# A four-layer graph network on one core: tiles ordered by block size, preparation rearranged, last layer rewritten

## The diff under test

Four parts. (1) In the survey, tiles are numbered so that blocks with the fewest tiles come first (the block that ends at the last edge stays last); this takes a comparison of all 50 x 50 block sizes. The table also gets the order of the blocks, which nothing else reads. (2) Destinations are loaded first, and the 49 counts over the destinations are split: 24 on ACT by a sum of signs, 25 on DVE. (3) In `tables`, the table is stored after the edge gathers can start; the keys and transposes come in the middle of the 62 groups; nodes are scaled by ACT (3 groups of 5 blocks) and DVE (7 groups) in four buffers; masks are made within layer 0's walk (`make_masks`, the statements of before) and stored from ACT's queue (`store_masks`). (4) The end of layer 3 is unrolled with deeper buffers: h and x come in five pieces each, the copies on GpSimd go (it adds h to x instead), the sigmoid becomes a tanh of half the argument one activation over 256 columns does both functions, one matmul of 256 columns replaces two of 128, and the output is written in five pieces within the loop.

```diff
+                sp.dma_start(dsti[:, :], dst.rearrange("(p c) -> p c", p=EP)).then_inc(dst_in, 16)
                 sp.dma_start(here[:, :], dst[0:E - 1].rearrange("(p c) -> p c", p=CP)).then_inc(pairs_in, 16)
                 sp.dma_start(there[:, :], dst[1:E].rearrange("(p c) -> p c", p=CP)).then_inc(pairs_in, 16)
-                sp.dma_start(dsti[:, :], dst.rearrange("(p c) -> p c", p=EP)).then_inc(dst_in, 16)
+                sp.wait_ge(dst_in, 16)
...
-                sp.wait_ge(rows_made, 1)
-                sp.dma_start(view(g.rows_d.tensor, 0, [[1, P], [P, TB]]), cuti[:, :],
-                             allow_slow_non_contiguous=True).then_inc(out, 16)
-                sp.dma_start(view(g.rows_d.tensor, TA, [[1, P], [P, TB]]), wini[:, :],
-                             allow_slow_non_contiguous=True).then_inc(out, 16)
-                sp.wait_ge(out, 32)
-                sp.dma_start(g.rows[:, :], g.rows_d).then_inc(out, 16)
-                sp.wait_ge(out, 48)
...
+                act.wait_ge(digits, 1)
+                for w in range(1, HALF):
+                    if w >= 3:
+                        act.wait_ge(signed, w - 2)
+                    nc.scalar.activation(junks[:, w % 2, :], digit[:, :], ACT.Sign, bias=edge[:, w:w + 1],
+                                         accum_out=below[:, w:w + 1]).then_inc(signed, 1)
...
+                dve.wait_ge(dst_in, 16)
+                c.step(nc.vector.tensor_scalar(part[:, :], dsti[:, :], 7, None, ALU.arith_shift_right))
+                nc.vector.tensor_copy(digit[:, :], part[:, :]).then_inc(digits, 1)
+                dve.wait_ge(digits, 1)
+                for w in range(HALF, NW):
+                    c.step(nc.vector.tensor_scalar(junk[:, :], digit[:, :], float(w), None, ALU.is_lt, ALU.add,
+                                                   accum_out=below[:, w:w + 1]))
...
-                dve.wait_ge(dst_in, 16)
-                c.step(nc.vector.tensor_scalar(part[:, :], dsti[:, :], 7, None, ALU.arith_shift_right))
-                c.step(nc.vector.tensor_copy(digit[:, :], part[:, :]))
-                for w in range(1, NW):
-                    c.step(nc.vector.tensor_scalar(junk[:, :], digit[:, :], float(w), None, ALU.is_lt, ALU.add,
-                                                   accum_out=below[:, w:w + 1]))
-                nc.vector.engine_nop().then_inc(counted, 1)
+                dve.wait_ge(signed, HALF - 1)
+                nc.vector.tensor_scalar(below[:, 1:HALF], below[:, 1:HALF], -0.5, 0.5 * EC, ALU.mult, ALU.add) \
+                    .then_inc(counted, 1)
...
-                c.step(nc.vector.tensor_tensor_scan(upto[:, :], g.ones[:, 0:NW], ntile[:, :], 0.0,
-                                                    ALU.mult, ALU.add))
-
-                c.step(nc.vector.tensor_tensor(tmp[:, :], upto[:, :], ntile[:, :], ALU.subtract))
-                c.step(nc.vector.scalar_tensor_tensor(base[:, :], tmp[:, :], -128.0, first[:, 0:NW],
+                c.step(nc.vector.tensor_scalar(final[:, :], first[:, 1:NW + 1], float(E), None, ALU.is_ge))
+                c.step(nc.vector.scalar_tensor_tensor(final[:, :], first[:, 0:NW], float(E), final[:, :],
+                                                      ALU.is_lt, ALU.mult))
+                c.step(nc.vector.scalar_tensor_tensor(size[:, :], final[:, :], float(TA), ntile[:, :], ALU.mult, ALU.add))
+                c.step(nc.vector.scalar_tensor_tensor(size[:, :], size[:, :], float(P), g.iota[:, 0:NW], ALU.mult, ALU.add))
+                c.step(nc.vector.tensor_tensor(ahead[:, :, :], size[:, :].unsqueeze(1).broadcast_to([P, NW, NW]),
+                                               size[:, :].unsqueeze(2).broadcast_to([P, NW, NW]), ALU.is_lt))
+                c.step(nc.vector.tensor_tensor(pairs[:, :, :], ahead[:, :, :],
+                                               ntile[:, :].unsqueeze(1).broadcast_to([P, NW, NW]), ALU.mult))
+                c.step(nc.vector.tensor_reduce(begin[:, :], pairs[:, :, :], X, ALU.add))
+                c.step(nc.vector.tensor_reduce(tmp[:, :], ahead[:, :, :], X, ALU.add))
...
+                c.step(nc.vector.scalar_tensor_tensor(base[:, :], begin[:, :], -128.0, first[:, 0:NW],
                                                       ALU.mult, ALU.add))
...
-                c.step(nc.vector.tensor_tensor(each[:, :, :], upto[:, :].unsqueeze(1).broadcast_to([P, TB, NW]), tiles,
+                c.step(nc.vector.tensor_tensor(each[:, :, :], begin[:, :].unsqueeze(1).broadcast_to([P, TB, NW]), tiles,
...
+                c.step(nc.vector.tensor_tensor(past[:, :, :], end[:, :].unsqueeze(1).broadcast_to([P, TB, NW]), tiles,
+                                               ALU.is_le))
+                c.step(nc.vector.tensor_tensor(each[:, :, :], each[:, :, :], past[:, :, :], ALU.subtract))
...
+    EVEN, LAY = 24, 30
...
-                for k in range(K):
-                    sp.wait_ge(sent, 5 * (k + 1))
-                    sp.dma_start(g.node_d[k * 5 * P:(k + 1) * 5 * P, :].rearrange("(w p) f -> p w f", p=P),
-                                 hn[:, k % 2, :, :]).then_inc(hn_out[k % 2], 16)
...
+                sp.wait_ge(out, 48)
+                sp.dma_start(g.rows[:, :], g.rows_d).then_inc(out, 16)
+                sp.wait_ge(out, 64)
                 sp.wait_ge(keyed, 1)
...
-                for b in range(2):
-                    sp.wait_ge(hn_out[b], 16 * (K // 2))
-                sp.wait_ge(masked, 1)
-                for k in range(2):
-                    sp.dma_start(view(g.ends_d.tensor, k * TA, [[1, P], [P, TB]]), ends[:, k, :],
-                                 allow_slow_non_contiguous=True).then_inc(ends_out, 16)
-                for b in range(TB):
-                    n = min(P, T - b * P)
-                    sp.dma_start(view(g.mask_d.tensor, b * P * HS * 4 * P, [[HS * 4 * P, n], [4 * P, HS], [1, 4 * P]]),
-                                 mask[0:n, b, :, :].rearrange("p k e -> p (k e)").unsqueeze(1)
-                                 .broadcast_to([n, HS, 4 * P])).then_inc(g.masks_out, 16)
...
+                    if LAY < i <= LAY + B8:
+                        b = i - LAY - 1
+                        if b == 0:
+                            pe.wait_ge(laid, 1)
+                        if b >= 2:
+                            pe.wait_ge(taken, b - 1)
+                        for k in range(3):
+                            t = nc.tensor.transpose(pt[b % 2][:, k * P:(k + 1) * P], rawf[:, b, k, :], g.ident[:, :])
+                        t.then_inc(turned, 1)
...
+                    if i == LAY:
+                        dve.wait_ge(got[1], 16 * B8)
+                        dl, keep = rawf[:, :, 1, :], ok[:, :, :]
...
+                dve.wait_ge(normed, NW)
+                for k in range(K):
+                    if k not in BY_ACT:
+                        if turn_of[k]:
+                            dve.wait_ge(hn_out[slot[k]], 16 * turn_of[k])
+                        nc.vector.tensor_tensor(
+                            hn[:, slot[k], :, :], g.h[:, 5 * k * D:5 * (k + 1) * D].rearrange("p (w f) -> p w f", f=D),
+                            nsrc[:, 5 * k:5 * (k + 1)].unsqueeze(2).broadcast_to([P, 5, D]), ALU.mult).then_inc(sent_d, 1)
...
+def make_masks(nc, g, dve, c):
...
+def store_masks(g, act):
+
+    act.wait_ge(g.masked, 1)
...
                 for q in range(R // G):
                     make_sel_and_add(q * G, q % 2, first=q < 2, adds=q > 0)
+                    if attr is not None and q == 1:
+                        make_masks(nc, g, dve, Chain(dve, sem(name + "_dv")))
...
             def _(act):
                 act.sem_inc(added, 2 * G + 1)
+                if attr is not None:
+                    store_masks(g, act)
...
-                    sp.dma_start(g.xh[:, :], g.stash_d).then_inc(fetched, 16)
+                    def fetch(k, start, landed):
+                        cols = slice(start + k * W * D, start + (k + 1) * W * D)
+                        sp.dma_start(g.xh[:, cols], g.stash_d[:, cols]).then_inc(landed, 16)
...
+                    fetch(0, 0, x_in[0])
+                    for k in range(1, K):
+                        fetch(k, NP, h_in[k])
+                        fetch(k, 0, x_in[k])
+                    for k in range(K):
+                        v0, v1 = k * W, min((k + 1) * W, LASTW)
+                        sp.wait_ge(summed, (k + 1) * W)
+                        sp.dma_start(out[v0 * P:v1 * P, :].rearrange("(w p) f -> p w f", p=P),
+                                     g.x[:, v0 * D:v1 * D].rearrange("p (w f) -> p w f", f=D)).then_inc(sent, 16)
+                    sp.dma_start(out[LASTW * P:N, :], g.x[0:REST, LASTW * D:(LASTW + 1) * D]).then_inc(sent, 16)
...
-                            nc.gpsimd.tensor_copy(zc[:, j, :], acc[:, bass.ds(v * AW, D)]).then_inc(copied, 1)
-                            nc.gpsimd.tensor_copy(hc[:, j, :], g.h[:, bass.ds(v * D, D)]).then_inc(copied, 1)
+                    for k in range(K):
```

(142 more changed lines are left out.)

272 lines of the change are left out of this document (130 added, 142 removed).

## The program it belongs to

```python
for layer in (L0, L1, L2, L3):
    h = jnp.maximum(_layernorm(x, axis=-1), 0.0)
    x = x + layer(h)      # L0 conv with edge features, L1 8-head attention + FFN + batchnorm,
                          # L2 two relational convs (8 edge types), L3 2-head attention, gated
# the end of L3:
x3 = agg + nodes @ Wskip + bskip                    # agg: attention sums over the edges
gate = jax.nn.sigmoid(jnp.concatenate([nodes, x3], axis=-1) @ Wgate)
fuse = jnp.tanh(x3 @ Wfuse)
return gate * fuse + (1.0 - gate) * nodes
```

## Where the time went without the edit

| what | value |
|---|---|
| time, median of 3 runs | 7038.53 us (7037.12 to 7042.94) |
| the profiled execution, its time | 7044.47 us |
| the profiled execution, its span | 7042.7 us |
| mean granted TensorE clock | 0.686 of full speed |
| busy, share of the span | PE 73%, PEld 53%, DVE 57%, ACT 14%, POOL 60% |
| DMA | 738.57 MB, mean 105 GB/s |

### Its profile

The page is one execution under the profiler, slowest core; times in us unless marked ns, Lnnn a source line. Parts: engine busy times, 40 slices in busy tenths (PEclk is TensorE's granted clock), DMA queues, the critical chain, the costliest instruction groups (busy, mean ns, idle before and its releaser), DMA issues. The chain is left out here.

```text
span 7042.7 us, 102801 instructions
## 1 busy us (share of the span) xinstructions
PE 5115.6 (73%) x22362; PEld 3712.7 (53%) x22362; DVE 4008.9 (57%) x11541; ACT 1018.7 (14%) x3021; POOL 4196.6 (60%) x4433
## 2 busy tenths in 40 slices
PE   3599999757777765597777778866666557777765
PEld 3487888636666654244444444444434346666655
DVE  7555555657777763246666663344444447776753
ACT  3100000331211111151000001100000121111116
POOL 1477777357777741004777773277777557777741
PEclk9656565777777775788677777855555567776766
DMA  1433333234444450045444444222222434444440
GB/s 44 119 104 105 104 105 105 77 118 131 133 136 131 135 123 17 0 202 189 131 130 128 130 131 107 107 53 53 52 52 53 74 119 135 133 134 133 133 111 18
DMA packets 408458, 738.57 MB, mean 105 GB/s; under 512 B 96410, under 2 KB 263155, under 8 KB 401124
## 3 DMA queue, kind: packets, MB, share of 16 engines
q0 software_dynamic: 173824, 438.05, 23.8%
q1 hardware_dynamic: 234260, 296.10, 12.4%
HBM read 614.99 MB, written 120.01 MB: 104 GB/s over the span
## 5 line engine op out<-in xcount | busy, mean ns | idle before, releaser
L1125 POOL DMA_INDIRECT xh<-pair_d,src_i x1664 | 1664.0, 1000 | 508.6 <-issue 498.5
L1813 POOL DMA_INDIRECT l2e_rows<-msg_d,msg_i x832 | 803.5, 966 | 759.0 <-ACTq L1807 505.6
L620 POOL DMA_INDIRECT l2f_rows<-msg_d,msg_i x832 | 786.9, 946 | 487.3 <-ACTq L614 233.9
L653 PE MATMUL l0e_ps<-l0e_rows,l0e_sel 128*128 128x256 f32 x1664 | 925.4, 657 | 91.4 <-DMA l0e_rows<-in_edge_attr_dram 48.3
L620 POOL DMA_INDIRECT l0e_rows<-node_d,src_i x832 | 788.6, 948 | 313.2 <-issue 233.3
L653 PE MATMUL l2f_ps<-l2f_rows,l2f_sel 128*128 128x128 f32 x1664 | 638.8, 487 | 419.6 <-DVE xh L687 218.1
L1847 PE MATMUL l2e_ps<-l2e_rows,l2e_sel 128*128 128x256 f32 x1664 | 711.9, 558 | 244.9 <-DMA l2e_rows<-msg_d,msg_i 196.3
L653 PEld LDWEIGHTS l2f_ps<-l2f_rows,l2f_sel 128*128 128x128 f32 x1664 | 416.6, 311 | 642.3 <-DVE xh L687 328.2
L1847 PEld LDWEIGHTS l2e_ps<-l2e_rows,l2e_sel 128*128 128x128 f32 x1664 | 378.0, 263 | 530.4 <-DVE l_acc L1888 242.0
L687 DVE TENSOR_TENSOR early_acc<-early_acc,l0e_ps 128x264 f32 x832 | 357.3, 429 | 413.8 <-PE l0e_ps L655 410.2
L655 PEld LDWEIGHTS l0e_ps<-l0e_of_rel,l0e_sel 128*128 128x128 f32 x1664 | 520.5, 313 | 132.5
(11 more groups left out here) (423 smaller groups left out, 7918.1 us busy)
## 6 DMA issues: line engine op xcount, KB each, us to landing
l0e_rows<-in_edge_attr_dram SPq DMA_DIRECT2D x832, 64.0 KB
msg_d<-l2a_msg SPq DMA_DIRECT2D x50, 1024.0 KB, 3.8
l1te_local<-local_d SPq DMA_DIRECT2D x52, 512.0 KB
xh<-pair_d,src_i POOLq DMA_INDIRECT x1664
l2e_local<-local_d SPq DMA_DIRECT2D x52, 512.0 KB
l3te_local<-local_d SPq DMA_DIRECT2D x52, 512.0 KB
msg_d<-l2b_msg SPq DMA_DIRECT2D x50, 512.0 KB
l0e_rows<-node_d,src_i POOLq DMA_INDIRECT x832
```

The costliest lines, as they stand in the source:

```text
L620: pool.indirect_dma_start(rows[:, t % R, 0:width], None, table, bass.IndirectOffsetOnAxis(index[:, t:t + 1], 0)).then_inc(gathered[t % R], 16)
L653: mm = nc.tensor.matmul(ps[b][s][:, 0:full], sel[:, b, s, :], rows[:, r, :], start=True, stop=True)
L1125: pool.indirect_dma_start(rows[:, t % R, :], None, g.pair_d, bass.IndirectOffsetOnAxis(g.src_i[:, t:t + 1], 0)).then_inc(gathered[n % RG], 16)
L1813: pool.indirect_dma_start(rows[:, t % R, :], None, table, bass.IndirectOffsetOnAxis(index[:, t:t + 1], 0)).then_inc(gathered[t % R], 16)
```

## Expected

The prediction put the change at the kernel's two ends, with TensorE bounding layer 3's new loop. Saving 66 us in the preparation, losing 8 to masks and saving 106 at layer 3's end gave 164 us: 6875 us, range 6830 to 6930.

## Timing with the edit

New time over old: 0.9732, so faster.

| | before | after |
|---|---|---|
| time, median of 8 runs | 7039.83 us (7037.06 to 7044.48) | 6850.4 us (6845.95 to 6860.11) |
| ratio, 95% interval | | 0.9732 (0.9722 to 0.9743) |
| span of the profiled execution | 7042.7 us | 6850.8 us |
| mean granted TensorE clock | 0.686 | 0.696 |

A forecast was written before the change was run, and what follows sets the result against it.

The forecast's parts named there:

- The forecast, 6875 us, faster: Whole kernel: 6875 us, range 6830 to 6930 us; faster by over 0.2% at 0.94, within 0.2% at 0.02.
- 66 - 8 + 106 = 164 us: Whole kernel: 66 us saved in the preparation, 8 given back by masks in the walk, 106 saved at layer 3's end.
- The walk of layer 0 starts at 200 us: Preparation: layer 0's first sums begin at 200 us instead of 266.2 us, 66 us saved.
- ranking took 11 us against 12: Preparation: ranking 50 x 50 block sizes gives back about 12 us of some 38 us gained in the survey's counting.
- 16.0 us wait for the table's trip: Preparation: the 16.0 us in which DVE waits for the table's trip through memory leave the path.
- The 195 us: Preparation: node stores, last in the new order, were put at 195 us; before, they ended at 220 us.
- Masks in the walk give back 8 us, because TensorE is full there: Layer 0's walk: making masks inside and storing them beside gathers costs about 8 us, TensorE being busy 49.89 of 50 us.
- TensorE bounds the new loop: Layer 3's end: with the chain broken up, TensorE should bound the loop; before, it was busy 31.83 of 50 us.
- It works 2.2, perhaps 1.9 us per block, so fifty blocks take 95 us: Layer 3's end: TensorE works about 2.2 us per block, perhaps 1.9 with fewer fresh starts; fifty blocks are 95 us.
- 14 us to fill and drain: Layer 3's end: 14 us to fill and drain on top of 95 us for fifty blocks, 109 us in all.
- The order of the tiles is worth nothing: Five walks: block order leaves the number of tiles and the work of each alone, so it was given nothing.
- The rival, 0.05 us more in each tile pass: Walks: the new order costs 0.05 us in each of 4160 tile passes, 208 us, 7083 us in all; slower at 0.04.

## Review

### Why the prediction was right, and where its sizes were off

The main cause: the kernel is 189 us faster because the end of layer 3 takes 87.5 instead of 215.5 us, and because the first walk starts at 198.2 instead of 266.2 us. The new end put alone into the kernel before gained 127 us. The larger part of that is one thing: the fifty activation-table loads of 1.283 us that the sigmoid brought on, and TensorE's clock, which rose once they were gone. With the sigmoid as a tanh and nothing else changed, the kernel before took 6951.78 instead of 7036.67 us; the end of layer 3 alone was 77.3 us shorter.

- *The forecast, 6875 us, faster.* Measured 6850.4 us. The sum foretold 66 - 8 + 106 = 164 us; the profiles show 68.0 at the start and 128.0 at the end, less 4.1 us in the walks, which is within what the walks differ by. The end came out near because two misses run against each other: the work of fifty blocks was put 35 us too long, and filling and draining 13 us too short.
- *The walk of layer 0 starts at 200 us.* It starts at 198.2, and the node stores end at 195.4 us, where 195 was put. Right, and three of its pieces hold: counting is split over two engines (with all but one of the counts on DVE again the start moved by 23.8 us), ranking took 11 us against 12, and of the 16.0 us wait for the table's trip 3.1 are left. But `tables`, which begins 36.5 us earlier, is only 16.1 us ahead when the out-degrees are ready, which no step foretold: the keys now stand among the groups, and the sources come later. The 195 us were put without a sum, so that they came true to 0.4 us is in part luck.
- *Masks in the walk give back 8 us, because TensorE is full there.* They gave back nothing that can be seen: the walk takes 1049.1 us with them and 1048.4 without (over all kernels here 1046.4 to 1049.4 with, 1044.9 to 1048.4 without). TensorE was busy 49.89 of 50 us at a granted clock of 0.50, the lower of its two levels, and it did not set the pace: GpSimd issues a gather every 1.25 us, 832 in 1042 us. The masks hold DVE for 9.7 us once, and the gathers go on meanwhile. TensorE, which needs 1.28 us per tile at the lower level, stood still beside them, later went through tiles in 0.65 us each, and 67 us behind the masks it was waiting for gathers again.
- *TensorE bounds the new loop.* Right: busy 20.00 of 20 us.
- *It works 2.2, perhaps 1.9 us per block, so fifty blocks take 95 us.* This is the step that failed; the term was mis-sized. It is 1.21 us, 60 us for fifty. The 2.2 us were busy time at a granted clock of 0.65 to 0.69 and taken for the size of the work. With the table loads gone the same matmuls took about 1.5 us per block (15.8 to 16.4 us busy of 20, at 1.85 us per block) at a clock of 1.00. The way from there to 1.21 is not the merging of two matmuls: at that clock one over 256 columns holds TensorE for 0.43 us (6773.42 to 6773.85 in the kernel after), and two over 128 hold it for 0.44 (6880.32 to 6880.76 in the kernel before with the tanh). What is seen is that TensorE no longer stops: with the new loop and a wait put into every block it worked 1.42 us per block. So the 0.3 us that the forecast allowed for fewer fresh starts were about right, and the clock was what it had left out.
- *What was overlooked.* The forecast read ACT as busy 33.26 of 50 us and did not ask with what: 64.2 of its 113 us in the loop were table loads, and TensorE waited 59.9 us for the copy behind them. The change of sigmoid to tanh, a detail in the diff, thus outweighed the deeper buffers. After it, the rest of the end (deeper buffers, one activation and one matmul for two, pieces of output) is worth another 51 us: 40 in the loop, 9.5 in the hidden output. Which of these gives how much of the 40 us was not tested.
- *14 us to fill and drain.* It took some 27 us (87.5 less 60.5). This term was mis-sized too: the first blocks came through the loop early, but GpSimd's additions of h to x held VectorE up, and without them the end took 76.3 us, 11 us less.
- *The order of the tiles is worth nothing.* Right: with the blocks in their old order and the same instructions the kernel took 6845.46 us. The rival, 0.05 us more in each tile pass or 208 us in all, did not come: the walks took 4.1 us more.

On the loads, the Trainium skill, "ScalarE: Activation LUTs", section "What ACT_TABLE_LOAD costs", gives 1283 ns for a load, and about 1380 ns of drain on top for each switch. The trace agrees with the first to the nanosecond (1283 ns, mean of 25) and does not show the second: in the kernel before a load began at 6902.70 us, 0.02 us after the last tanh ended, and the copy behind it started at 6903.99, 0.01 us after the load.

On the additions, the Trainium skill, "SBUF — State Buffer", section "Who interferes with whom", says that a VectorE instruction with two inputs in SBUF contends with a GpSimd instruction that reads SBUF. The trace agrees: 2.96 us beside the additions, 0.28 us without them.

What is argued and not shown: that the shorter gaps are the reason for the higher clock. Shown is that in this loop the mean granted clock stood at 0.65 to 0.69 with gaps of up to 2.9 us and at 1.00 with gaps of 0.7 us and less, whether TensorE was busy 75% or all of the time; and that in the kernel after the same matmul took 0.60 us, then 1.06 behind a stand-still of 8.27 us, and 0.60 again later. Against a rule by the length of the gap stands layer 0's walk, where the clock fell (at about 287 us) with gaps of 0.31 to 0.54 us, one ahead of each tile. What decides stays open.

### What to carry to other kernels

Where an engine's busy share is to bound a loop, look first at what its busy time is made of (table loads are busy time of ScalarE and nobody's work) and at which granted clock it was measured; a matmul's duration from a stretch at 0.69 is not what it took at 1.00 (2.2 and 1.5 us per block for the same matmuls). A sigmoid beside copies in a loop can be had as a tanh of half the argument, with the factor folded into an operation that is there anyway. TensorE busy all the time at a granted clock of 0.50 still had room here: layer 0's walk took in 9.7 us of masks on DVE without getting longer, since GpSimd's gathers set its pace. And an addition given to an idle GpSimd was not free here: VectorE worked on two operands in SBUF at the same time, and it cost 11 us.

### What the runs showed of the hardware that was not expected

- The copy behind the sigmoids and tanhs had a table load of its own ahead of it, so that each pair of blocks paid two loads, 2.57 us; with tanh in the sigmoid's place none of the copies, identities and tanhs had one.
- TensorE's granted clock was 1.00 over a whole loop in which it idled a quarter of the time, in gaps of 0.5 us, and 0.65 to 0.69 in a loop with a gap of up to 2.9 us per 7 us. Yet in layer 0's walk it fell with gaps of 0.31 to 0.54 us, one ahead of each tile (2.62 us busy of 4.20). Taking the table loads away gained more than the loads, 77.3 us against 64.2; in the same step TensorE's busy time fell from 2.2 to 1.5 us per block.
- VectorE operations with two operands in SBUF were held up for most of the GpSimd addition beside them: additions of 1280 columns took 3.5 us each, and three VectorE operations of 128 columns 2.96, 2.85 and 2.97 us in place of 0.28.
- The walks, the same instructions in several of the kernels, took between 6549.1 and 6561.0 us from one profiled execution to another (6548 to 6565 us over all kernels here): a difference under some 12 us in this kernel is read better from its own stretch than from the total.
- Layer 0's walk went at the pace of GpSimd's gathers, 1.25 us each (0.95 of work, 0.30 between two), in both kernels; TensorE, at a mean granted clock of 0.50 to 0.64 there, took 1.28 us per tile or, once the clock had risen, 0.65 until it waited for a gather.
